# Scattering stage of a graph-and-mixer network: ScalarE's order of work, one later row product, and two transfers on another queue

## The chip, the cores and the metric

The kernel runs on one core of a Trainium2 chip. The metric is device time in microseconds of one execution; lower is better. The core has a TensorE (PE, with its weight loads shown as PEld), a VectorE (DVE), a ScalarE (ACT), a GpSimd (POOL) and a SyncE (SP). SP and POOL issue DMAs here, each on a queue of its own: SP's is q1, the hardware queue, and POOL's is q0, the software queue of the profile. Instructions of an engine run in the order in which they are written; engines wait for each other through semaphores (`wait_ge`).

## The reference, cut to what matters

The network has two blocks on 4096 tokens of 128 features, held as 32 tiles of 128 tokens. The first block is a graph convolution and a slice attention with a mixer; the second a graph attention and a layer of experts. The lines that the edited stage computes are the last matrix product of the slice attention, the residual, the layer normalisation before the graph attention, and the attention's factors:

```python
out = jnp.einsum('bhgc,bhng->bhnc', ot, sw)          # tokens x 512
x = x + (out @ out_w.T + out_b)                       # "scatter": swT x way_back, added to x
xn = (x - mean(x)) / sqrt(var(x) + 1e-5)              # layernorm, into the graph attention
feat_1 = xn @ a[:128]; feat_2 = xn @ a[128:]          # two numbers a token
e = leaky_relu(feat_1 + feat_2.T, 0.2)
U = softmax(where(adj > 0, e, -9e15), axis=1)
```

The kernel takes the softmax apart: exp of the scores is a product of a factor of the row (from feat_1) and one of the column, with another pair of factors where leaky_relu bends. `r_rows` holds the row factors of all 4096 tokens, the same on all 128 partitions; `token` holds column factors.

## The kernel before, in words

The kernel is one program of stages, each an `nc.Block()` in which every engine has its own list; all engines meet at a stage's end. The graph convolution, the slice attention's gathering (`slice_gather`) and its mixer (`mixer`) come first. They leave in DRAM `swT_dram` (the attention weights, transposed, 32 tiles of 128 x 512) and `x_kept` (the tokens x), and in SBUF `way_back` (the 512 x 128 matrix of the way back). The first two groups of swT are already in SBUF (`first_swT`), and the first 12 tiles of x are fetched by the mixer (`x_back[0]`).

The stage of the change is `scatter_and_factors`. It works in NB = 8 groups of 4 tiles (512 tokens). For group g:

- SP (L1188) loads swT of group g, two DMAs of 512 KB, for g = 2 to 7, into one of two buffers; from g = 4 on it waits until the scatter of group g-2 is done, which read that buffer.
- TensorE `scatter(g)` (L1341): 16 products, shown as 32 matmuls of 128x128, into one of two PSUM banks; it waits for the load and for the add of group g-2.
- VectorE `add(g)` (L1265): adds the result to x; for group 0 and group 3 (BACK_FIRST = 12 tiles) it waits for x to be back. Then four `bn_stats` (L1268) and four `bn_aggr` (L1271) for mean and variance.
- POOL (L1200) stores the added x of group g to DRAM (`x_dram`, 256 KB).
- ScalarE `roots(g)` (L1209): the square root of the variance.
- VectorE `invert(g)` (L1277, L1278): its reciprocal, and the shift.
- ScalarE `normalise(g)` (L1215): four activations that normalise x in place. It waits for `invert(g)`, and for the store of group g to have landed, since that reads the same x.
- VectorE `products(g)` (L1287, L1289): x times the two attention rows (`a_rows`), and the sums, `feats`.
- ScalarE `diagonals(g)` (L1224): the identity times feat_1, four tiles, one of two buffers.
- TensorE `products(g)` (L1349): all ones times the diagonals gives feat_1 on all partitions, one of two PSUM banks.
- ScalarE `copy_rows(g)` (L1231): copies that to `r_rows`.

After the last group VectorE takes the maximum over feat_2 (with POOL's `partition_all_reduce`, L1202), ScalarE takes exponentials (L1247, L1251), and the two last row copies follow. `coef` (five numbers of the reference's `temp`, for a sigmoid) is exponentiated at L1241; that is the first Exp of the stage, and the profile shows a table load of ScalarE there.

POOL's list begins with the fetch of the other 20 tiles of x from `x_kept` (L1194, 1280 KB) and of the attention rows (L1195, 128 KB), and then takes the stores. ScalarE's order in turn k is `normalise(k-1)`, `roots(k)`, `diagonals(k-1)`, `copy_rows(k-2)`; VectorE's is `invert(k-1)`, `add(k)`, `products(k-1)`; TensorE's is `scatter(k)`, `products(k-2)`.

Of the kernel before, what the change touches and what calls it, by code (L numbers as in the profile page):

```python
# [22 lines left out]
ACT = mybir.ActivationFunctionType  # L23
# [3 lines left out]
P = 128  # L27
N = 4096
F = 128
NT = N // P  # L30
BANK = 512
NB = N // BANK
# [745 lines left out]
BACK_FIRST = 12  # L778
# [360 lines left out]
def scatter_and_factors(core, st):  # L1139
# [4 lines left out]
    nc, a = core.nc, core.args  # L1144
# [6 lines left out]
    a_rows = st.sb("a_rows", [P, 2, F])  # L1151
# [9 lines left out]
    a_in = st.sem("a_in")  # L1161
# [14 lines left out]
    exped = st.sem("exped")  # L1176
# [4 lines left out]
    with st.block() as block:  # L1181
        @block.sync
        def _(sp):
            for g in range(2, NB):
                if g >= 4:
                    sp.wait_ge(scattered, g - 1)
                for c in range(2):
                    sp.dma_start(swT[:, g % 2, c, :, :, :].rearrange("p q k n -> p q (k n)"),  # L1188
                                 core.swT_dram[4 * g + 2 * c:4 * g + 2 * c + 2].rearrange("q p n -> p q n")).then_inc(swT_in[g % 2], 16)

        @block.gpsimd
        def _(pool):

            pool.dma_start(core.x[:, BACK_FIRST:NT, :], core.x_kept[:, BACK_FIRST:NT, :]).then_inc(core.x_back[1], 16)  # L1194
            pool.dma_start(a_rows[:, :, :].rearrange("p k f -> p (k f)"), a["L1_gnn_a"].partition_broadcast(P)).then_inc(a_in, 16)  # L1195
            for g in range(NB):
                pool.wait_ge(added, g + 1)
                if g >= 2:
                    pool.wait_ge(normed, g - 1)
                pool.dma_start(x_groups[g], core.x[:, 4 * g:4 * g + 4, :]).then_inc(saved[g % 2], 16)  # L1200
            pool.wait_ge(top_ready, 1)
            nc.gpsimd.partition_all_reduce(top_all[:, :], top[:, :], P, RMAX).then_inc(top_ready, 1)  # L1202

        @block.scalar
        def _(act):
            def roots(g):
                tiles = slice(4 * g, 4 * g + 4)
                act.wait_ge(counted, g + 1)
                nc.scalar.activation(root[:, tiles], mv[:, tiles, 1], ACT.Sqrt, bias=eps[:, 0:1]).then_inc(rooted, 1)  # L1209

            def normalise(g):
                act.wait_ge(by_vector, 2 * g + 1)
                act.wait_ge(saved[g % 2], 16 * (g // 2 + 1))
                for t in range(4 * g, 4 * g + 4):
                    ins = nc.scalar.activation(core.x[:, t, :], core.x[:, t, :], ACT.Identity, scale=rstd[:, t:t + 1], bias=shift[:, t:t + 1])  # L1215
                ins.then_inc(normed, 1)

            def diagonals(g):
                act.wait_ge(by_vector, 2 * g + 2)
                if g >= 2:  # L1220
                    act.wait_ge(rows_done, g - 1)
                for q in range(4):
                    t = 4 * g + q
                    ins = nc.scalar.activation(diag[:, g % 2, q * P:(q + 1) * P], core.ident[:, :], ACT.Copy, scale=feats[:, 0, t:t + 1])  # L1224
                ins.then_inc(diag_ready, 1)

            def copy_rows(g):
                act.wait_ge(rows_done, g + 1)

                act.wait_ge(scattered, 2)  # L1230
                nc.scalar.activation(core.r_rows[:, g * BANK:(g + 1) * BANK], rows_ps[:, g % 2, :], ACT.Copy).then_inc(rows_copied, 1)  # L1231

            act.wait_ge(core.coef_in, 16)
            for k in range(NB + 1):
                if k >= 1:
                    normalise(k - 1)
                if k < NB:
                    roots(k)
                if k == NB:

                    nc.scalar.activation(core.coef[:, :], core.coef[:, :], ACT.Exp, scale=-1.0).then_inc(exped, 1)  # L1241
                if k >= 1:
                    diagonals(k - 1)
                if 2 <= k < NB:
                    copy_rows(k - 2)
            act.wait_ge(expo_ready, 1)
            nc.scalar.activation(expo[:, 0:3, :], expo[:, 0:3, :], ACT.Exp).then_inc(exped, 1)  # L1247
            for c in range(2):
                part = core.r_rows[:, c * N // 4:(c + 1) * N // 4]
                act.wait_ge(rows_raised, c + 1)  # L1250
                nc.scalar.activation(part, part, ACT.Exp, scale=SLOPE - 1.0).then_inc(exped, 1)  # L1251
            for g in range(NB - 2, NB):
                copy_rows(g)
            act.wait_ge(exped, 4)
            act.wait_ge(rows_copied, NB)
# [74 lines left out]
        @block.tensor  # L1330
        def _(pe):
            def scatter(g):
                if g < 2:
                    pe.wait_ge(core.first_in[g], 16)
                else:
                    pe.wait_ge(swT_in[g % 2], 32 * (g // 2))
                    pe.wait_ge(added, g - 1)
                for q in range(4):
                    for k in range(4):
                        part = core.first_swT[:, 1 - g, q, k, :] if g < 2 else swT[:, g % 2, q // 2, q % 2, k, :]  # L1340
                        last = nc.tensor.matmul(out_ps[:, g % 2, q, :], part, core.way_back[:, k, :],  # L1341
                                                start=k == 0, stop=k == 3)
                last.then_inc(scattered, 1)

            def products(g):
                pe.wait_ge(diag_ready, g + 1)
                if g >= 2:
                    pe.wait_ge(rows_copied, g - 1)
                nc.tensor.matmul(rows_ps[:, g % 2, :], ones[:, :], diag[:, g % 2, :], start=True, stop=True).then_inc(rows_done, 1)  # L1349

            pe.wait_ge(ones_ready, 1)
            for k in range(NB + 2):
                if k < NB:
                    scatter(k)
                if k >= 2:
                    products(k - 2)


HIGH, LOW, NEG_HIGH, MARK_HIGH = range(4)
# [465 lines left out]
def graph_attention(core):  # L1825
    with core.stage("attn") as st:
        core.weigh = st.sb("weigh", [P, NT, 9], BF16)
        core.token = st.sb("token", [P, NT, 4])
        core.x0 = st.sb("x0", [P, NT])
        core.two = st.sb("two", [P, 2, NT])  # L1830
        core.r = st.sb("r", [P, NT])
        core.top_all = st.sb("top_all", [P, 1])
        with core.stage("scat") as s:
            scatter_and_factors(core, s)
        with core.stage("att") as s:
            core.psum = core.late.ps("psum", [P, NB, BANK])
            expert_weights(core)
            attention_passes(core, s)
# [473 lines left out]
```

## Time and profile before

| | us |
|---|---|
| median of 3 runs (lowest, highest) | 1136.79 (1136.64, 1137.99) |
| the profiled execution's own time | 1133.48 |
| its span, first to last instruction | 1131.7 |
| PE busy over the span | 1004.3 (89%) |
| DVE busy | 776.8 (69%) |
| ACT busy | 584.4 (52%) |
| POOL busy | 29.6 (3%) |
| DMA: 200.76 MB, mean rate | 177 GB/s |

The span is what the trace's instructions cover, and times in the trace count from its start. Busy times are sums over all stages of one execution, so a stage with other limits doesn't show in them; the edited stage is read from its own stretch below. The granted clock is that of TensorE: 1.00 is 2.4 GHz, 0.50 is 1.2 GHz, and its mean over the execution is 0.968.

### The profile page before, as it was taken

The numbers are of one execution on the slowest core, as the hardware profiler recorded it, in microseconds if no ns is written. First come the engines' busy times: TensorE is split into PE (matmuls) and PEld (weight loads), VectorE is DVE, ScalarE is ACT, GpSimd is POOL, SyncE is SP. The second block draws the span as 40 slices with busy tenths as digits, with TensorE's granted clock in tenths as the row PEclk, the third lists the DMA queues.
The fourth block names the chain that finished last, engine by engine and source line by source line (L and its number), as shares of the span: only waits on it lengthen the run. The fifth ranks groups of instructions, "written<-read, shape, count | busy, mean of one in ns | idle before, by whom it ended". The sixth has DMA issues, their size and how long they took to land. (4 is left out here: it accounts for less than half of the span.)

```text
span 1131.7 us, 12066 instructions
## 1 busy us (share of the span) xinstructions
PE 1004.3 (89%) x3980; PEld 504.4 (45%) x3980; DVE 776.8 (69%) x1219; ACT 584.4 (52%) x1057; POOL 29.6 (3%) x46
## 2 busy tenths in 40 slices
PE   1897889999689876859999999899999999999997
PEld 1333333444366656713444443334444444445554
DVE  4333444444599553779998899898876699957742
ACT  4444333222589542575555554546655666545564
POOL 0000000000010011100000000000000020000000
PEclk9899999999899888969999999999999999999999
DMA  8999999996433475400000000000000899447884
GB/s 284 419 421 420 418 418 420 419 393 252 169 112 112 150 273 208 149 10 1 0 1 1 1 1 1 0 1 1 1 0 1 301 184 209 155 148 276 295 313 159
DMA packets 74975, 200.76 MB, mean 177 GB/s; under 512 B 7013, under 2 KB 21253, under 8 KB 66470
## 3 DMA queue, kind: packets, MB, share of 16 engines
q1 hardware_dynamic: 68870, 184.18, 43.1%
q0 software_dynamic: 6048, 15.86, 6.1%
q8 instruction: 30, 0.49, 0.2%
q14 instruction: 27, 0.22, 0.1%
HBM read 140.26 MB, written 17.83 MB: 140 GB/s over the span
## 5 line engine op out<-in xcount | busy, mean ns | idle before, releaser
L1774 PE MATMUL late_psum<-att_z,keep_x 128*128 128x512 f32 x1024 | 455.7, 600 | 15.0 <-DVE att_z L1570 10.2
L1541 ACT ACTIVATE att_z<-rows_r_rows,attn_token 128x2048 f32<-128x2048 f32 x127 | 265.8, 2095 | 194.7 <-PE late_psum L1774 194.7
L1570 DVE SCALAR_TENSOR_TENSOR att_z<-att_z,attn_token,masked_mask 128x2048 f32<-128x2048 f32 x127 | 297.1, 2345 | 42.0 <-ACT att_z L1541 40.8
L1774 PEld LDWEIGHTS late_psum<-att_z,keep_x 128*128 128x128 f32 x1024 | 191.5, 191 | 260.0 <-issue 230.5
L484 PE MATMUL gcn_acc<-gcnp_cols,gcnp_y 128*128 128x512 f32 x480 | 218.4, 613 | 40.7 <-DMA gcnp_cols<-in_adjT 21.2
L484 PEld LDWEIGHTS gcn_acc<-gcnp_cols,gcnp_y 128*128 128x128 f32 x480 | 92.1, 196 | 166.3 <-issue 162.2
L361 ACT ACTIVATE gcnp_rows<-gcnp_rows 128x1344 f32<-128x1344 f32 (+7 forms) x56 | 75.8, 1353 | 149.0 <-DMA gcnp_rows<-in_adj 148.4
L427 DVE TENSOR_SCALAR masked_mask<-gcnp_cols 128x2048 uint8<-128x2048 f32 x64 | 77.1, 1223 | 19.4 <-DMA gcnp_cols<-in_adjT 19.2
L1579 DVE TENSOR_SCALAR att_lower<-att_z,attn_token 128x2048 uint8<-128x2048 f32 x64 | 82.2, 1286 | 6.8 <-DVE att_z L1570 0.5
L2017 ACT ACTIVATE mlp_hT<-late_psum,masked_mask 128x64 f32<-128x64 f32 x256 | 56.2, 329 | 36.6 <-PE late_psum L2153 36.2
L2062 DVE COPY mlp_rows<-late_psum 128x256 f32<-128x256 f32 x64 | 27.1, 423 | 46.1 <-PE late_psum L2144 37.5
L605 ACT ACTIVATE rows_r_rows<-slig_logits,slig_neg_top 128x64 f32<-128x64 f32 x256 | 54.4, 372 | 6.7 <-DVE slig_neg_top L643 6.7
L688 PE MATMUL slig_logits<-keep_wc,rows_r_rows 128*128 128x512 f32 x64 | 32.2, 628 | 3.7 <-ACT rows_r_rows L598 3.7
L412 DVE SCALAR_TENSOR_TENSOR keep_rowsum<-gcnp_part_sum,gcnp_below 128x1 f32<-128x1 f32 x16 | 3.5, 220 | 46.3 <-ACT gcnp_rows L361 46.2
L696 PE MATMUL slig_gath<-rows_r_rows,slice_sw 128*128 128x128 f32 x256 | 32.6, 282 | 2.0 <-DVE slice_sw L652 2.0
L1737 PE MATMUL late_psum<-att_lower,attn_weigh 128*6 128x512 fp8e4 x256 | 33.1, 379 | 0.0
L1737 PE MATMUL late_psum<-masked_mask,attn_weigh 128*3 128x512 fp8e4 x256 | 33.0, 379 | 0.0
L2144 PE MATMUL late_psum<-mlp_picked,mlp_hT 128*64 128x256 f32 x240 | 32.5, 392 | 0.0
L696 PEld LDWEIGHTS slig_gath<-rows_r_rows,slice_sw 128*128 128x128 f32 x256 | 31.2, 198 | 2.7 <-DVE slice_sw L652 2.7
L2144 PE MATMUL late_psum<-mlp_picked,mlp_h0T 128*64 128x256 f32 x224 | 29.5, 384 | 2.2 <-DMA mlp_picked<-masked_mask 1.9
L2153 PE MATMUL late_psum<-keep_ident,mlp_rows 128*128 128x128 f32 x128 | 26.3, 287 | 4.4 <-DVE mlp_rows L2062 4.4
L1349 PE MATMUL scat_rows_ps<-scat_diag,scat_ones 128*128 128x512 f32 x16 | 11.8, 824 | 20.6 <-ACT scat_diag L1224 20.6
(332 smaller groups left out, 872.4 us busy)
## 6 DMA issues: line engine op xcount, KB each, us to landing
gcnp_cols<-in_adjT SPq DMA_DIRECT2D x64, 1024.0 KB, 10.5
mlp_picked<-masked_mask SPq DMA_DIRECT2D x60, 512.0 KB, 3.6
masked_mask<-in_L_ffn_WrT SPq DMA_DIRECT2D x2, 4096.0 KB, 18.5
masked_mask<-masked_mask POOLq DMA_DIRECT2D x2, 4096.0 KB, 39.7
gcnp_rows<-in_adj SPq DMA_DIRECT2D x12, 672.0 KB, 8.8
gcnp_rows<-in_adj SPq DMA_DIRECT2D x8, 928.0 KB, 9.9
gcnp_rows<-in_adj SPq DMA_DIRECT2D x8, 800.0 KB, 11.8
scat_swT<-swT_scratch SPq DMA_DIRECT2D x12, 512.0 KB, 4.9
```

The source lines that it names most:

```text
L361: nc.scalar.activation(rows[:, n % SLOTS, 0:hi - lo], rows[:, n % SLOTS, 0:hi - lo], ACT.Copy, accum_out=part_sum[:, t, k:k + 1]).then_inc ...
L427: nc.vector.tensor_scalar(core.mask[:, t, h * HALF:(h + 1) * HALF], cols[:, 2 * (t % 2) + k, :], 0.0, MARK, ALU.is_gt, ALU.mult).then_inc( ...
L484: last = nc.tensor.matmul(acc[:, c, :], y[:, t % 2, :], cols[:, 2 * (t % 2) + k // 4, (c % 4) * BANK:(c % 4 + 1) * BANK], start=t == 0, st ...
L605: ins = nc.scalar.activation(e[:, b, k * G:(k + 1) * G], logits[:, b, k // H, (k % H) * G:(k % H + 1) * G], ACT.Exp, bias=neg_top[:, b, k: ...
L696: nc.tensor.matmul(gath[:, g, :], sw[:, m % 2, at:at + P], xn[:, m, q, :], start=False, stop=False)
L1541: nc.scalar.activation(z[:, n % RING, :], core.r_rows[:, half * HALF:(half + 1) * HALF], ACT.Relu, scale=core.token[:, j, LOW:LOW + 1], bi ...
L1570: nc.vector.scalar_tensor_tensor(out=zn, in0=zn, scalar=core.token[:, j, HIGH:HIGH + 1], in1=core.mask[:, j, half * HALF:(half + 1) * HALF ...
L1579: nc.vector.tensor_scalar(lower[:, at:at + HALF], z[:, n % RING, :], core.token[:, j, MARK_HIGH:MARK_HIGH + 1], MARK, ALU.is_gt, ALU.mult) ...
L1737: last = nc.tensor.matmul(core.psum[at:at + w.shape[1], SUM_BANKS[half][k // 2], :], w, byte.bitcast(F8), start=False, stop=j == NT - 1)
L1774: last = nc.tensor.matmul(core.psum[:, ACC_BANKS[p][half][k], :], core.x[:, j, :], z[:, n % RING, k * BANK:(k + 1) * BANK], start=j == 0, ...
L2017: ins = nc.scalar.activation(hT[l][:, t % 2, k, part], back_ps[:, l, k * P + s * TOK:k * P + (s + 1) * TOK], ACT.Relu, bias=bias[:, l, k, ...
L2144: ins = mm(layer_ps[s * TOK:(s + 1) * TOK, l, 0:HID], h, weights[:, k * HID:(k + 1) * HID], start=k == 0, stop=k == KH - 1)
```

## The change

The fetch of the 20 tiles of x and of the attention rows moves from POOL's queue to SP's: the rows are its first issue, and the tiles go between the loads of group 2 and of group 3. ScalarE's turn k becomes `normalise(k-1)`, `diagonals(k-2)`, `copy_rows(k-3)`, `roots(k)`; the exponential of `coef` and the diagonals of the last group follow after the loop. TensorE's row product goes from two groups behind the scatter to three. VectorE's list is as it was. Waits and buffers are not changed.

```diff
         @block.sync
         def _(sp):
+            sp.dma_start(a_rows[:, :, :].rearrange("p k f -> p (k f)"), a["L1_gnn_a"].partition_broadcast(P)).then_inc(a_in, 16)
             for g in range(2, NB):
                 if g >= 4:
                     sp.wait_ge(scattered, g - 1)
                 for c in range(2):
                     sp.dma_start(swT[:, g % 2, c, :, :, :].rearrange("p q k n -> p q (k n)"),
                                  core.swT_dram[4 * g + 2 * c:4 * g + 2 * c + 2].rearrange("q p n -> p q n")).then_inc(swT_in[g % 2], 16)
+                if g == 2:
+
+                    sp.dma_start(core.x[:, BACK_FIRST:NT, :], core.x_kept[:, BACK_FIRST:NT, :]).then_inc(core.x_back[1], 16)
 
         @block.gpsimd
         def _(pool):
-
-            pool.dma_start(core.x[:, BACK_FIRST:NT, :], core.x_kept[:, BACK_FIRST:NT, :]).then_inc(core.x_back[1], 16)
-            pool.dma_start(a_rows[:, :, :].rearrange("p k f -> p (k f)"), a["L1_gnn_a"].partition_broadcast(P)).then_inc(a_in, 16)
             for g in range(NB):
...
             for k in range(NB + 1):
                 if k >= 1:
                     normalise(k - 1)
+                if k >= 2:
+                    diagonals(k - 2)
+                if k >= 3:
+                    copy_rows(k - 3)
                 if k < NB:
                     roots(k)
-                if k == NB:
-
-                    nc.scalar.activation(core.coef[:, :], core.coef[:, :], ACT.Exp, scale=-1.0).then_inc(exped, 1)
-                if k >= 1:
-                    diagonals(k - 1)
-                if 2 <= k < NB:
-                    copy_rows(k - 2)
+
+            nc.scalar.activation(core.coef[:, :], core.coef[:, :], ACT.Exp, scale=-1.0).then_inc(exped, 1)
+            diagonals(NB - 1)
             act.wait_ge(expo_ready, 1)
...
             pe.wait_ge(ones_ready, 1)
-            for k in range(NB + 2):
+            for k in range(NB + 3):
                 if k < NB:
                     scatter(k)
-                if k >= 2:
-                    products(k - 2)
+                if k >= 3:
+                    products(k - 3)
```

## Rows read from the trace of the kernel before

**Rows 1.** Stretches: from:to and length, busy by engine (instructions), granted clock, DMA share, GB/s.
```profile
432.20:449.07 16.87, 10.98 (x96) 10.79 (x96) 6.88 (x25) 2.13 (x6) 2.66 (x4) 0.97 0.87 303
449.07:461.72 12.65, 11.20 (x68) 9.53 (x68) 9.21 (x30) 6.60 (x19) 1.50 (x2) 0.77 0.33 108
461.72:485.37 23.65, 15.25 (x105) 12.38 (x104) 18.46 (x58) 13.94 (x40) 3.01 (x4) 1.00 0.43 143
485.37:496.80 11.43, 4.15 (x4) 1.00 (x4) 6.21 (x23) 9.32 (x20) 0.38 (x1) 0.51 0.00 0
```

**Rows 2.** Waits in 430 to 498, total us, times, longest us.
```profile
PEld scat_rows_ps L1349 <- ACT scat_diag L1224: 23.9, 7, 7.1
...
ACT scat_diag L1224 <- DVE scat_feats L1289: 17.9, 8, 2.5
```

**Rows 3.** Timeline of the stage's start: start, us, engine, line, operation [idle before].
```profile
437.51 0.77 POOL L1200 DMA_DIRECT2D x_scratch<-keep_x  x1 [3.71 <-DVE keep_x L1265]
...
439.90 3.74 PE L1341 MATMUL scat_out_ps<-keep_wc,scat_swT 128*128 128x128 f32 x32
...
441.08 0.76 POOL L1200 DMA_DIRECT2D x_scratch<-keep_x  x1 [2.81 <-DVE keep_x L1265]
...
444.86 1.65 ACT L1215 ACTIVATE keep_x<-keep_x,scat_shift,scat_rstd 128x128 f32<-128x128 f32 x4 [5.93 <-DMA x_scratch<-keep_x]
...
449.07 0.17 DVE L1277 RECIPROCAL scat_rstd<-scat_root 128x4 f32<-128x4 f32 x1
```

**Rows 4.** Timeline of the steady part, and one later turn of TensorE.
```profile
457.36 0.69 DVE L1265 TENSOR_TENSOR keep_x<-scat_out_ps,keep_x 128x512 f32<-128x512 f32 x1 [2.49 <-PE scat_out_ps L1341]
...
459.28 1.26 DVE L1287 TENSOR_TENSOR scat_prod<-keep_x,scat_a_rows 128x512 f32<-128x512 f32 x2
...
461.72 0.17 DVE L1277 RECIPROCAL scat_rstd<-scat_root 128x4 f32<-128x4 f32 x1
461.84 1.28 ACT L1224 ACTIVATE scat_diag<-keep_ident,scat_feats 128x128 f32<-128x128 f32 x4 [2.13 <-DVE scat_feats L1289]
...
462.00 0.68 DVE L1265 TENSOR_TENSOR keep_x<-scat_out_ps,keep_x 128x512 f32<-128x512 f32 x1
...
463.50 1.64 ACT L1215 ACTIVATE keep_x<-keep_x,scat_shift,scat_rstd 128x128 f32<-128x128 f32 x4
...
465.04 0.28 ACT L1209 ACTIVATE scat_root<-scat_mv,late_eps 128x4 f32<-128x4 f32 x1
465.17 1.29 DVE L1287 TENSOR_TENSOR scat_prod<-keep_x,scat_a_rows 128x512 f32<-128x512 f32 x2 [1.16 <-ACT keep_x L1215]
...
474.99 0.30 PEld L1349 LDWEIGHTS scat_rows_ps<-scat_diag,scat_ones 128*128 128x128 f32 x2 [1.41 <-ACT scat_diag L1224]
...
475.96 3.73 PE L1341 MATMUL scat_out_ps<-keep_wc,scat_swT 128*128 128x128 f32 x32
```

**Rows 5.** Timeline of the stage's end.
```profile
488.80 1.28 ACT L1241 ACT_TABLE_LOAD   x1
...
491.39 1.28 ACT L1224 ACTIVATE scat_diag<-keep_ident,scat_feats 128x128 f32<-128x128 f32 x4 [1.09 <-DVE scat_feats L1289]
...
492.97 0.29 ACT L1247 ACTIVATE scat_expo<-scat_expo 128x96 f32<-128x96 f32 x1 [0.30 <-DVEq L1309]
...
493.82 2.00 ACT L1251 ACTIVATE rows_r_rows<-rows_r_rows 128x1024 f32<-128x1024 f32 x2 [0.56 <-DVE rows_r_rows L1314]
```

**Rows 6.** DMAs issued at 462.98, 474.81 (alone), 462.19 and 433.67: KB, us to landing.
```profile
x_scratch<-keep_x POOLq DMA_DIRECT2D x1, 256.0 KB, 6.0
...
x_scratch<-keep_x POOLq DMA_DIRECT2D x1, 256.0 KB, 2.7
...
scat_swT<-swT_scratch SPq DMA_DIRECT2D x1, 512.0 KB, 5.9
...
scat_swT<-swT_scratch SPq DMA_DIRECT2D x1, 512.0 KB, 11.7
```

**Rows 7.** The scatter's instructions alone in 452 to 454; columns as in rows 1, PE and PEld only.
```profile
452.00:454.00 2.00, 1.61 (x8) 1.61 (x8) 0.50 0.24 72
```

## The prediction

> **What bounds the kernel now.** The order of reading is: where the edited stage lies and how full its engines are, then who waits for whom in it, then its order in time, then the landings of its DMAs. The table of stretches gives the stage as 432.20 to 496.80, 64.6 of a span of 1131.7 us [rows 1]; all engines meet at its end, so what it loses or gains goes to the end of the kernel in full. It is cut where VectorE starts the reciprocal of groups 1, 3 and 7. In the steady part (461.72 to 485.37, four groups) a group takes 23.65/4 = 5.91 us, yet PE is busy 15.25 of 23.65, DVE 18.46, ACT 13.94, and the DMA engines 0.43. No resource is full, so a loop of waits sets the pace. The waits show it: ScalarE's diagonals wait for VectorE's feature sums 17.9 us in eight times, and TensorE's row product for the diagonals 23.9 in seven, the longest 7.1 [rows 2].
>
> The steady loop, in rows [rows 4]: products of group 2 start 459.28, the feature sums are done and the diagonals start 461.84; behind them on ScalarE come a row copy and then the normalisation of group 3, at 463.50; it ends and VectorE's products of group 3 start at 465.17. So 459.28 to 461.84 is 2.56, to 463.50 is 1.66, to 465.17 is 1.67: 5.89, the period. In it VectorE idles while ScalarE normalises, and ScalarE idles while VectorE multiplies. The normalisation of group 3 needs only the reciprocal at 461.72, so it could have started about 0.3 later, but it stands behind diagonals that wait for VectorE.
>
> The start of the stage is slow for another reason [rows 3]. The store of group 0 is issued at 437.51 and ScalarE, held 5.93 by it, starts to normalise at 444.86, so it landed 7.3 after its issue, where a store with nothing beside it lands in 2.7 [rows 6]. It shares the POOL queue with the 20 tiles of tokens. Because TensorE has the row product of group 0 in front of the scatter of group 3, TensorE stands still from 443.64 (439.90 + 3.74) for the longest wait of [rows 2], 7.1, until about 450.6, and its clock is at 0.50, the 1.2 GHz level, when it resumes [rows 7].
>
> **The change, part by part.** I write R_g for the start of the reciprocal of group g. Before: R1 449.07, R3 461.72, R7 485.37.
>
> (a) ScalarE's order, and the row product one group later. Nothing is added: the same 32 normalisations, 32 diagonals, 8 row copies, 8 products. The order within a turn becomes normalise(g), diagonals(g-1), copy(g-2), root(g+1). VectorE's own work for a group, from starts in the timeline when it is never kept waiting [rows 4]: products to reciprocal 459.28 to 461.72 = 2.44; reciprocal to add 461.72 to 462.00 = 0.28; add to products 457.36 to 459.28 = 1.92. Sum 4.64. Does ScalarE keep up? Its normalisation can start about R+0.30 (0.26 of VectorE work and a semaphore) and takes 1.67, so R+1.97; VectorE comes to its products at R+0.28+1.92 = R+2.20. Cover 0.23. Then diagonals and copy 1.66 and a root of 0.28: ScalarE is through at about R+3.9, and the next reciprocal is at R+4.64. Does TensorE? A row product and a scatter take 474.99 to 475.96+3.73 = 479.69, so 4.70. That is 0.06 more than VectorE, but the first scatters are early and pay it (below). So the period goes from 5.91 to 4.64, VectorE full.
>
> (b) The 20 tiles and the attention rows go from POOL's queue to SP's. SP now issues rows, load 2, the tiles, load 3; two more issues of about 0.45 each delay load 2 a little, which is needed only at 439.90. POOL has 1.1 us less to issue and was idle. The store of group 0 is alone on its queue. Bounds for its landing: 2.7 after issue [rows 6], 440.2; and 444.8 as now. In the steady part the stores issued while loads were in flight took 5.0 or 6.0 (one row of 6.0 stands for three [rows 6]), and in this stretch the engines are full with the same bytes (share 0.87 [rows 1]). I take 5.0: 442.5. Then R1 = 442.5 + (449.07 - 444.86 = 4.21) = 446.7 instead of 449.07. The store of group 1 is issued at 441.08 [rows 3] and by 5.0 to 6.0 lands at 446.1 to 447.1, where it is needed at 447.0. The tiles are needed at the add of group 3, R2+0.28 = 451.6; with two loads of 1 MB and 1.3 MB of tiles in the one queue they come long before. Load 3's second half now lands at 445.3 (433.67 + 11.7 [rows 6]). It stands behind the tiles instead of beside them, the same bytes in all: I leave it at 445.
>
> (c) Chain check, group by group, R2 = 451.3, R3 = 456.0, R4 = 460.6, R5 = 465.3, R6 = 469.9, R7 = 446.7 + 6 x 4.64 = 474.5. Scatter 3: from 445 to 449.2 (needed R2+0.28, 451.6). Diagonals of group g are done at about R(g+1)+3.2; scatter 4 behind the product of group 0 (449.9) ends 454.6; scatter 5 behind product 1 (454.5) ends 459.2, its load issued at 449.2 lands 5.3 to 6.3 later, by 455.5; scatter 6 ends near 464.6 to 465.3 (needed 465.6); scatter 7 ends 469.3 to 470.3 (needed 470.2). All within 0.1 us, with 2 us of lead at the start of it. Stores: issued about R+1.27, needed at next R+0.30, so they may take 3.7, and 0.2 more from the cover. A load is issued about 2.6 before each store; measured pairs had it 1.0 to 1.2 before, and those stores landed 0.6 to 0.9 after the load. A load lands 5.3 to 6.3 after its scatter ends [rows 6], so two or three stores may be late by up to 0.8. I add 0.8 for all of this: R7 = 475.3. Gain to R7: 485.37 - 475.3 = 10.1.
>
> The Trainium skill (DMA: Bandwidth & Descriptors, "Queues, rings and completion order") speaks against part of this: a DMA's semaphore increment is written only after every earlier write of that DMA engine, across its queues. So a queue of its own need not give the store its landing early. The rows agree in kind: the store issued at 462.98 landed 6.0 later, at 469.0, 0.9 behind the load (462.19 + 5.9 = 468.1) [rows 6]. Read strictly, with the tiles and load 3 counted as earlier, the store of group 0 would land where it does now; that is a rival below.
>
> (d) The end. Before, normalise(7) ends at 488.80 where the table load starts [rows 5], so it starts at 487.15 (1.65 each [rows 3]), 1.78 after R7, since diagonals 6 and a copy are ahead; after, at R7+0.30. So products of group 7 and everything behind them come 1.48 earlier. But ScalarE must now put diagonals 6, copy 5, the table load and the exponential of the coefficients between normalise(7) and diagonals 7: 0.30 + 1.67 + 1.66 + 1.28 + 0.3 (taken as the 0.29 of the next exponential) + 1.28 = R7+6.5 [rows 4, 5]. The exponential of the 96 columns started at 492.97, R7+7.60; 1.48 less is R7+6.12, so it is 0.4 late and, 0.29 long, done at R7+6.8. The next on ScalarE needs VectorE's raised rows, at 493.82 before, so R7+6.97. The lateness is hidden. The last copy needs product 7, which takes 2.1 at the slow clock behind diagonals 7, R7+8.6, and the copies come at 495.8 - 485.37 - 1.48 = R7+8.9. Tail gain 1.48 (upper bound; if 0.4 shows, 1.1).
>
> Sum: 10.1 + 1.5 = 11.6 us, rounded down for the tail to 11.5. On the profiled execution 1133.5 becomes 1122.0; its span is 1131.7, 1.8 less than its time. The median of the runs is 1136.8, 3.3 above that execution, and nothing in the change touches that: 1125.3.
>
> **Rivals.**
> 1. Stores become the wait. Two groups then take 1.27 + L + 0.04 + 1.64 + 0.03 + 2.44 = L + 5.4, with L the landing time: L = 5.0 gives 5.2 a group, L = 6.0 gives 5.7. For: every store in company took this. Against: the load is now issued 1.5 us earlier relative to the store. R7 = 446.7 + 31.2 to 34.2 = 477.9 to 480.9; gain 7.5 to 4.5, plus 1.5: 1127.8 to 1130.8.
> 2. The queue move gives nothing (the rule above): group 0 is normalised at 444.86 and only order counts. R7 = 449.07 + 27.84 = 476.9, gain 8.5 + 1.5 = 10.0; less (c)'s 0.8, 9.2: 1127.6.
> 3. The order doesn't do what it says: the round trip remains at 5.91. Only the missing pause of TensorE, the start and the tail count: R7 = 446.7 + 6 x 5.91 = 482.2, gain 3.2 + 1.5: 1132.1. Against: nothing in ScalarE's new order waits for this group's sums ahead of the next normalisation.
> 4. Better: the first store lands as a lone one, 440.2, and VectorE is ready for products 0 at 442.0. R1 = 444.5, but scatter and load allow R7 no earlier than about 472.9. Gain 12.5 + 1.5 = 14: 1122.8.
> 5. Slower: TensorE stays at 1.2 GHz through groups 3 to 7. At 0.50 eight scatter matmuls lie 0.21 apart [rows 7], so 32 take 6.9, and with the row product (4.15/2 = 2.1 at 0.51 [rows 1]) a group takes about 9, over VectorE's 4.64. Scatter 3 from 445 ends at 452, scatter 7 at 488, R7 = 492.4: 7 later, less 1.5, so 1142. In general the change loses from a mean period of (485.37 + 1.48 - 446.7)/6 = 6.7 on. For: the clock did fall while TensorE stood still for 7 us. Against: the longest pause becomes about 1.4 us, and even before, the clock came back within one scatter.
>
> **How the numbers follow.** Forecast 0.55, rival 1 0.22 (mostly its milder end), rival 2 0.08, rival 3 0.05, rival 4 0.05, rival 5 0.02, and 0.03 for an unseen cost that cancels the gain. The range holding 8 in 10 goes from 1122.6 to 1130.8: rival 4's end below, rival 1's above. A measurement of this kernel tells 0.2%, 2.3 us, from no change. Rivals 1 to 4 are all over it. Faster 0.95, same 0.02, slower 0.03.
>
> **What would show it.** In the changed trace: reciprocals of groups 2 to 7 4.6 to 4.9 apart; DVE over 95% busy there; the wait of diagonals for feature sums near nothing except for group 7; products starting directly behind the aggregates (if they wait for the normalisation, which waits for a store, rival 1); the first normalisation at 442 to 443.5 (if 444.8, rival 2); clock 1.0 from group 3 to 7; the stage 52 to 54 us long. I am wrong if the period stays above 5.2, or if a stage outside this one changes by over 1 us.

## The result and the profile after

The changed kernel takes 1128.79 us (median of 5 runs, 1125.03 to 1129.26) against 1136.64 (5 runs of the kernel before, the three of the table above among them); the ratio is 0.9919, 95% interval 0.9900 to 0.9937. That is 7.9 us less, where 11.5 were forecast: 1125.3, with a range of 1122.6 to 1130.8. Two later sets of the same kernel gave 0.9910 (0.9894 to 0.9926) and 0.9922 (0.9906 to 0.9937).

The profiled execution took 1125.03, its span is 1123.2. The stage has fallen from 64.6 [rows 1] to 57.5 us; ahead of it are 432.17 (432.20 before), behind it 633.5 (634.9 before), in which nothing was changed. So 7.1 of the 8.5 us by which the spans differ lie in the stage. The other 1.4 are more than the 1 us that the prediction allowed outside the stage, but they are within what differs from one execution to the next: what lies behind the stage took 633.5, 638.0 and 634.0 in three profiles of the changed kernel, and 632.2 to 638.0 over all thirteen of this text. The first view is the table of stretches, cut where those of [rows 1] are cut: stage start, reciprocal of group 1, of group 3, of group 7, stage end.

```profile
432.17:449.76 17.59, 16.48 (x128) 16.10 (x128) 6.88 (x26) 2.13 (x6) 1.56 (x2) 0.89 0.77 292
449.76:459.87 10.11, 6.84 (x36) 5.55 (x37) 9.11 (x29) 6.49 (x19) 1.50 (x2) 0.83 0.47 157
459.87:479.61 19.74, 15.07 (x105) 11.89 (x103) 18.22 (x57) 13.94 (x40) 3.00 (x4) 1.00 0.48 160
479.61:489.66 10.05, 4.15 (x4) 1.01 (x4) 6.22 (x23) 9.09 (x20) 0.38 (x1) 0.54 0.00 0
```

Against [rows 1]: the start is 0.7 longer, not shorter; groups 1 to 3 take 10.1 instead of 12.7; four steady groups 19.74 instead of 23.65, with DVE busy 92% instead of 78%; the end 10.05 instead of 11.43. The engines do the same work. The waits of the stage, in the columns of [rows 2]:

```profile
PEld scat_rows_ps L1350 <- ACT scat_diag L1225: 14.3, 4, 4.3
ACT keep_x L1216 <- DMA x_scratch<-keep_x: 11.2, 4, 5.1
...
DVE scat_prod L1288 <- ACT keep_x L1216: 6.9, 4, 3.6
...
PE scat_out_ps L1342 <- DMA scat_swT<-swT_scratch: 2.1, 2, 1.5
```

The wait of diagonals for feature sums, 17.9 us in [rows 2], is gone from the list. In its place ScalarE waits 11.2 us in four times for a store to land. The timeline shows each: the number in brackets is the idle time of the engine.

```profile
432.54 9.07 PE L1342 MATMUL scat_out_ps<-keep_wc,rows_r_rows 128*128 128x128 f32 x64 [1.73 <-DVE scat_ones L1293]
...
439.06 0.80 POOL L1201 DMA_DIRECT2D x_scratch<-keep_x  x1 [24.07 <-DVE keep_x L1266]
...
445.54 1.65 ACT L1216 ACTIVATE keep_x<-keep_x,scat_shift,scat_rstd 128x128 f32<-128x128 f32 x4 [5.07 <-DMA x_scratch<-keep_x]
...
449.76 0.17 DVE L1278 RECIPROCAL scat_rstd<-scat_root 128x4 f32<-128x4 f32 x1
...
454.39 0.17 DVE L1278 RECIPROCAL scat_rstd<-scat_root 128x4 f32<-128x4 f32 x1
...
455.72 1.65 ACT L1216 ACTIVATE keep_x<-keep_x,scat_shift,scat_rstd 128x128 f32<-128x128 f32 x4 [2.56 <-DMA x_scratch<-keep_x]
457.41 1.29 DVE L1288 TENSOR_TENSOR scat_prod<-keep_x,scat_a_rows 128x512 f32<-128x512 f32 x2 [0.72 <-ACT keep_x L1216]
...
465.98 1.65 ACT L1216 ACTIVATE keep_x<-keep_x,scat_shift,scat_rstd 128x128 f32<-128x128 f32 x4 [2.23 <-DMA x_scratch<-keep_x]
...
470.83 1.65 ACT L1216 ACTIVATE keep_x<-keep_x,scat_shift,scat_rstd 128x128 f32<-128x128 f32 x4 [1.36 <-DMA x_scratch<-keep_x]
...
479.61 0.17 DVE L1278 RECIPROCAL scat_rstd<-scat_root 128x4 f32<-128x4 f32 x1
```

Where no store is late, two reciprocals lie 4.63 apart (449.76 to 454.39), as forecast. Behind 454.39 the normalisation would start at 454.79; it starts 0.9 later, VectorE stands 0.72 in front of its products, and the next reciprocal comes after 5.48. The first line shows something else: the scatters of groups 0 and 1 took 9.07 us, 7.41 before. The granted clock was 0.50, the 1.2 GHz level, in 432 to 436; before, it was 1.00 from 432 on.

### The profile page after: what moved, and what is told of

Read it like the earlier page. It is cut to its first block and busy times, and to the rows that moved or that the text cites. A ratio compares the mean times of both kernels' runs of the same rounds, so it can differ in the third digit from the quotient of the medians.

```text
span 1123.2 us, 12066 instructions
## 1 busy us (share of the span) xinstructions
PE 1001.8 (89%) x3980; PEld 503.1 (45%) x3980; DVE 776.3 (69%) x1219; ACT 583.9 (52%) x1057; POOL 27.8 (2%) x44
## 5 line engine op out<-in xcount | busy, mean ns | idle before, releaser
L420 DVE TENSOR_SCALAR gcnp_y<-keep_x,gcnp_mean,gcnp_scale 128x127 f32<-128x127 f32 x32 | 11.1, 347 | 21.8 <-PE gcn_acc L484 20.7
```

## The experiments

Eleven runs were made, in three sets, each with its own runs of the kernel before: median 1135.39 for order_only, queue_only, store_not_waited and changed_again, 1135.41 for changed_third, ring_again and ring_tiles_on_pool, 1136.42 for the others. Differences below are against the median of the same set. The numbers of each profile are measured from the stage's start (the memset of eps on VectorE). "Six groups" is from the reciprocal of group 1 to that of group 7, and "tail" from there to the stage's end.

| kernel | median us | ratio (95%) | group 0, 1 scatters | group 1's reciprocal | six groups | tail |
|---|---|---|---|---|---|---|
| before | 1136.64 | 1 | 7.41 | 16.79 | 36.30 | 11.43 |
| changed | 1128.79 | 0.9919 (0.9900-0.9937) | 9.07 | 17.59 | 29.85 | 10.05 |
| changed_again | 1126.89 | 0.9910 (0.9894-0.9926) | 7.41 | 16.22 | 28.46 | 10.05 |
| changed_third | 1126.90 | 0.9922 (0.9906-0.9937) | 9.04 | 17.67 | 29.53 | 10.05 |
| order_only | 1127.32 | 0.9927 (0.9912-0.9943) | 9.23 | 17.46 | 29.20 | 10.06 |
| queue_only | 1136.33 | 1.0008 (0.9998-1.0018) | 9.04 | 17.68 | 37.11 | 11.42 |
| scalar_order_only | 1142.98 | 1.0058 (1.0037-1.0079) | 7.41 | 16.30 | 46.77 | 10.1 |
| product_later_only | 1136.10 | 0.9996 (0.9983-1.0009) | 9.04 | 17.68 | 35.35 | 11.43 |
| store_not_waited | 1121.59 | 0.9876 (0.9859-0.9894) | 9.04 | 13.81 | 27.80 | 10.05 |
| tiles_held | 1127.71 | 0.9923 (0.9899-0.9947) | 9.04 | 14.95 | 32.32 | 10.06 |
| ring_for_stores | 1121.49 | 0.9889 (0.9863-0.9916) | 10.31 | 15.09 | 28.27 | 10.05 |
| ring_again | 1122.15 | 0.9887 (0.9865-0.9908) | 9.04 | 13.81 | 28.28 | 10.05 |
| ring_tiles_on_pool | 1122.19 | 0.9883 (0.9866-0.9899) | 9.09 | 13.87 | 28.26 | 10.05 |

### The two halves of the change

**order_only**: the changed kernel with the two transfers back at the head of POOL's list.

```diff
         def _(sp):
-            sp.dma_start(a_rows...)                    # attention rows
...
-                if g == 2:
-                    sp.dma_start(core.x[:, BACK_FIRST:NT, :], ...)
...
         def _(pool):
+            pool.dma_start(core.x[:, BACK_FIRST:NT, :], ...)
+            pool.dma_start(a_rows...)
```

> ScalarE's new order and the later row product, with the tiles and rows left on POOL's queue. Theory (the order is nearly the whole gain, the queue move little): the store of group 0 lands at 444.8 as before, reciprocals of groups 1 to 7 lie about 5.0 apart as in the changed kernel (4.98), the tail is 10.0 after the last one; 7 to 9 us under before. Rival (both parts matter): tokens on POOL's queue hold the stores back in every group, spacing 5.5 or more, gain under 5.

8.1 us under before, the same as the changed kernel. **queue_only** is the reverse edit on the kernel before.

> The tiles and rows on SP's queue, with ScalarE's and TensorE's old orders. Theory: spacing stays 5.9 and the tail 11.4; the first normalisation starts at 445 to 445.5 as in the changed kernel, so the time is that of before within 1.5 us. Rival (the queue move frees the first store, and the changed kernel only lost it to a late scatter 0): normalisation of group 0 at 442 to 443.5, 2 to 3 us under before.

0.9 over before, interval 0.9998 to 1.0018: no gain. Its six groups take 37.11 against 36.30; the difference lies between the reciprocals of groups 2 and 3 (8.04 against 7.22), where scatter 3 takes 5.75 instead of 4.93, at half clock for longer. The two rows are the normalisations of group 0 in the two, first order_only, then queue_only.

```profile
446.35 1.65 ACT L1215 ACTIVATE keep_x<-keep_x,scat_shift,scat_rstd 128x128 f32<-128x128 f32 x4 [4.79 <-DMA x_scratch<-keep_x]
```

```profile
445.91 1.65 ACT L1216 ACTIVATE keep_x<-keep_x,scat_shift,scat_rstd 128x128 f32<-128x128 f32 x4 [5.18 <-DMA x_scratch<-keep_x]
```

That is 13.25 and 13.47 after the respective stage start (433.10, 432.44). With the tiles on POOL's queue (the first) the store is no later. The rival expectations of both runs, that the tiles' queue holds the store back, fall.

**changed_again** and **changed_third** are the changed kernel unedited.

> The changed kernel once more. It separates what repeats from what belongs to one execution: if the half clock in the scatter of group 0 (9.07 us for groups 0 and 1 instead of 7.41) is chance, it is absent here and the first add comes at 4.3 after the stage's start; if the change causes it, it repeats. Time 1125 to 1129 either way.

> The changed kernel, as the partner of the ring on one chip: ratio 0.991 to 0.992, R1 at 16 to 17.7 after the stage's start, the next six groups in 28.5 to 29.9.

The half clock in the first scatter was absent in the one and present in the other, so one execution differs from the next by 1.6 us there. Executions with the same clock there can be compared for the queue. At full clock the first normalisation comes 12.58 after the stage's start with the tiles on POOL's queue (before), and 12.01 and 12.08 on SP's (changed_again, scalar_order_only); with the clock at half for a part, 13.25 and 13.46 on POOL's (order_only, product_later_only), and 13.37 to 13.47 on SP's (the changed kernel, changed_third, queue_only). That is 0.5 for SP's queue in the one case and nothing in the other, where the prediction had 2.4.

### The two halves of the order

**scalar_order_only**: TensorE's product back to two groups behind.

```diff
-            for k in range(NB + 3):
+            for k in range(NB + 2):
                 if k < NB:
                     scatter(k)
-                if k >= 3:
-                    products(k - 3)
+                if k >= 2:
+                    products(k - 2)
```

> ScalarE's new order and the queue move, with TensorE's row product as before, two groups behind the scatter. Theory (both halves are needed): diagonals of a group come about 3.3 after the next reciprocal, then TensorE's 4.7 for a product and a scatter, then VectorE's add, statistics and products: two groups take 12.4, spacing 6.2, so 1 to 2 us over the changed order's gain is lost in every group and the time is that of before or above. Rival (the row product's place is free): spacing 4.98 as in the changed kernel.

6.6 us slower than before, so both halves are needed; but the spacing is 7.8, not 6.2. In the timeline of scalar_order_only one pair of groups, reciprocals 466.68 to 482.84:

```profile
466.68 0.17 DVE L1278 RECIPROCAL scat_rstd<-scat_root 128x4 f32<-128x4 f32 x1
...
468.42 1.65 ACT L1216 ACTIVATE keep_x<-keep_x,scat_shift,scat_rstd 128x128 f32<-128x128 f32 x4 [3.75 <-DMA x_scratch<-keep_x]
...
471.29 2.07 PE L1350 MATMUL scat_rows_ps<-scat_diag,scat_ones 128*128 128x512 f32 x2 [4.58 <-ACT scat_diag L1225]
...
473.15 5.29 PE L1342 MATMUL scat_out_ps<-keep_wc,scat_swT 128*128 128x128 f32 x32
...
478.49 0.69 DVE L1266 TENSOR_TENSOR keep_x<-scat_out_ps,keep_x 128x512 f32<-128x512 f32 x1 [5.56 <-PE scat_out_ps L1342]
...
482.84 0.17 DVE L1278 RECIPROCAL scat_rstd<-scat_root 128x4 f32<-128x4 f32 x1
```

It takes 16.16, where 12.4 was expected. TensorE's product and scatter take 471.29 to 478.44 = 7.15 instead of 4.70, since the clock is 0.50 in 470 to 476 after a wait of 4.58 for the diagonals; and the normalisation waits for a store, 1.34 late (468.42 instead of 466.68 + 0.40). 12.4 + 2.45 + 1.34 = 16.2. The chain was right; the clock and the store were forgotten in it. (The profile is of the execution that took 1149.05: its stage is 73.2 long, 8.6 over before, where the medians differ by 6.6, so a median execution has somewhat less than 7.8 a group.) So the loss of rival 5, a clock at 0.50 in the scatters, does exist where a product stands in front of the next scatter.

**product_later_only** is TensorE's half of the diff on the kernel before.

> The kernel before with only TensorE's row product one group later. Theory: spacing stays 5.9 in the steady part, since ScalarE's order makes the round trip; TensorE no longer stands still before the scatter of group 3, so the first reciprocals come closer together, 0 to 1.5 us under before. Rival (ScalarE's row copy, which comes early in its turn, now waits for a product behind the next scatter): spacing over 6, slower than before by 1 us or more.

0.3 under before with an interval over both signs. The six groups take 35.35, 5.9 each; 0.95 less than before, from the pause ahead of scatter 3. That pause cost VectorE little: before, it spent 7.22 between the reciprocals of groups 2 and 3 and now 5.92, but the neighbours gave 0.3 back.

### The stores

**store_not_waited**: the stores read a constant tile `still`, so the tokens may be overwritten at once. The traffic is the same, but the kernel leaves the tokens out of what it stores.

```diff
+    still = st.sb("still", [P, 4, F])
...
-                pool.dma_start(x_groups[g], core.x[:, 4 * g:4 * g + 4, :])...
+                pool.dma_start(x_groups[g], still[:, :, :])...
...
             def normalise(g):
                 act.wait_ge(by_vector, 2 * g + 1)
-                act.wait_ge(saved[g % 2], 16 * (g // 2 + 1))
...
+            own(nc.vector.memset(still[:, :, :], 0.5))
```

> The changed kernel, but each store reads a constant tile instead of the tokens, so that ScalarE has no store to wait for; the stored tokens are left out of the result. The traffic is the same. Theory (stores' landings are what keeps the spacing at 4.98 and the start late): the spacing is 4.64 from group 1 on, or 4.7 where the load of a group binds, and the first normalisation starts within 0.2 of its reciprocal; 5 to 7 us under the changed kernel. Rival (the loads of swT, or TensorE's clock, take over): spacing 4.9 or more, gain under 4.

5.3 us under changed_again, on the same chip. Its first normalisation and the reciprocals of groups 1, 2 and 7:

```profile
442.25 1.65 ACT L1216 ACTIVATE keep_x<-keep_x,scat_shift,scat_rstd 128x128 f32<-128x128 f32 x4 [0.44 <-DVE scat_shift L1279]
...
447.28 0.17 DVE L1278 RECIPROCAL scat_rstd<-scat_root 128x4 f32<-128x4 f32 x1
...
451.91 0.17 DVE L1278 RECIPROCAL scat_rstd<-scat_root 128x4 f32<-128x4 f32 x1
...
475.08 0.17 DVE L1278 RECIPROCAL scat_rstd<-scat_root 128x4 f32<-128x4 f32 x1
```

475.08 - 447.28 = 27.80, six times 4.63. TensorE still waits for two loads, 1.32 before 447.77 and 0.49 before 461.84, but neither reaches VectorE, and the clock is 1.00 in the whole of the six groups. So the excess over 4.64 a group in the changed kernel is the waiting for stores.

**tiles_held**: the 20 tiles are issued behind load 3, and only when store 0 has landed.

```diff
-                if g == 2:
+                if g == 3:
+                    sp.wait_ge(saved[0], 16)
                     sp.dma_start(core.x[:, BACK_FIRST:NT, :], ...)
```

> The changed kernel, but SP issues the 20 tiles only behind load 3 and when the store of group 0 has landed. Theory (the store lands late because 1.3 MB of tiles are moved in front of it or beside it): the landing falls from 6.4 to 6.7 after issue to 3.5 to 4.5, group 0 is normalised 2 to 3 us earlier, the kernel 1.5 to 3 us under the changed one. Rival (a store lands with whatever transfer is in flight, here load 3): still 5.5 or more, no gain.

The landings of the stores of groups 0 and 1, issued at 439.97 and 443.55, and their normalisations:

```profile
x_scratch<-keep_x POOLq DMA_DIRECT2D x1, 256.0 KB, 3.8
...
x_scratch<-keep_x POOLq DMA_DIRECT2D x1, 256.0 KB, 7.8
```

```profile
443.83 1.65 ACT L1216 ACTIVATE keep_x<-keep_x,scat_shift,scat_rstd 128x128 f32<-128x128 f32 x4 [2.45 <-DMA x_scratch<-keep_x]
...
451.43 1.65 ACT L1216 ACTIVATE keep_x<-keep_x,scat_shift,scat_rstd 128x128 f32<-128x128 f32 x4 [5.75 <-DMA x_scratch<-keep_x]
```

Half of the theory holds: without the tiles beside it the store of group 0 lands in 3.8 instead of 6.4, and group 1's reciprocal comes 2.6 earlier. The gain forecast for the kernel doesn't come: the tiles now run beside the store of group 1, which takes 7.8, and the six groups take 32.3. The same bytes delay one store or the other; the ratio is that of the changed kernel.

**ring_for_stores**, **ring_again**: the version that the experiments point to. The add writes into a ring of two group buffers, the stores read it, ScalarE normalises out of it into `core.x`; a store has a whole turn more to land.

```diff
+    ring = st.sb("ring", [P, 2, 4 * F])
...
-                if g >= 2:
-                    pool.wait_ge(normed, g - 1)
-                pool.dma_start(x_groups[g], core.x[:, 4 * g:4 * g + 4, :])...
+                pool.dma_start(x_groups[g], ring[:, g % 2, :]...)
...
             def normalise(g):
-                act.wait_ge(saved[g % 2], 16 * (g // 2 + 1))
-                    ... nc.scalar.activation(core.x[:, t, :], core.x[:, t, :], ...)
+                    ... nc.scalar.activation(core.x[:, t, :], ring[:, g % 2, tile t], ...)
...
+            for k in range(2):
+                act.wait_ge(saved[k], 16 * NB // 2)
...
             def add(g):
+                if g >= 2:
+                    dve.wait_ge(saved[g % 2], 16 * (g // 2))
-                nc.vector.tensor_tensor(xg[:, g, :], out_ps..., xg[:, g, :], ALU.add)
+                nc.vector.tensor_tensor(ring[:, g % 2, :], out_ps..., xg[:, g, :], ALU.add)
...
-                    ins = nc.vector.bn_stats(core.stats[:, t, :], core.x[:, t, :])
+                    ins = nc.vector.bn_stats(core.stats[:, t, :], ring[:, g % 2, tile t])
```

> The changed kernel with the sum of residual and scatter written to a ring of two group buffers; stores read the ring, ScalarE normalises from the ring into the tokens, and VectorE's add of group g waits for the store of group g-2. Nothing is left out. Theory (only the landing of the stores kept the spacing at 4.98): spacing 4.64, first normalisation at once, stage 51 to 52 us, 5 us under the changed kernel, like the run that stored a constant. Rival (the wait comes back at the add, since a store in company lands 5 to 6.7 after issue): spacing stays over 4.8.

> The ring kernel beside the changed kernel on one chip. Theory: the waits for stores cost the changed kernel 3 to 5 us, so the ring's ratio to before is 0.987 to 0.989 and the changed kernel's 0.991 to 0.992. Rival: the ring's lead was one chip's scatter, and the two medians are within 1.5 us.

1121.49 and 1122.15 us. On one chip with changed_third (1126.90) the ring's interval, 0.9865 to 0.9908, and the changed kernel's, 0.9906 to 0.9937, all but part: 4.8 us by the medians. Its stretches (first set), as in the first fence above but with the six groups in one:

```profile
432.85:447.94 15.09, 14.71 (x105) 14.72 (x106) 6.77 (x26) 2.24 (x6) 1.55 (x2) 0.78 0.73 270
447.94:476.21 28.27, 23.76 (x165) 18.87 (x163) 27.13 (x85) 20.43 (x59) 4.50 (x6) 1.00 0.60 205
476.21:486.26 10.05, 4.15 (x4) 1.00 (x4) 6.22 (x23) 9.09 (x20) 0.38 (x1) 0.53 0.00 0
```

VectorE is busy 27.13 of 28.27: it is now the bound. The first of the six groups takes 5.05 in all three ring profiles, the add of group 2 starting 0.4 late. The profile ascribes the idle time to no other engine. It is not the store of group 0, for which this add waits: in ring_again that had landed at 445.3 (issued at 439.02, 6.3), and the add starts at 446.64. The cause stays open. With this, and the slow first scatters of that profile (10.31), the stage of ring_for_stores is 53.4 long where 51 to 52 were expected.

**ring_tiles_on_pool** puts tiles and rows back on POOL's queue in the ring kernel.

> The ring kernel with tiles and rows back on POOL's queue. Theory (which queue carries the tiles is of no account): the same as the ring within 1 us. Rival (stores queued behind the tiles on POOL's queue are late, and the add of group 2 now waits for the store of group 0): R2 comes 1 us or more later than in the ring.

1122.19 against 1122.15, group 2's reciprocal at 5.04 behind group 1's in both. No difference, for the second time.

## Why the prediction was right or wrong

The direction and its cause were right, and the time is in the range; the forecast gain, 11.5, is 1.46 times the measured 7.9. The nearest of the stated times is rival 2's, 1127.6: the three medians of the changed kernel are 1128.79, 1126.89 and 1126.90. Of the signs, the reciprocals where no store is late and the vanished wait came as written; a stage of 52 to 54 (57.5), VectorE over 95% busy (92% in the four steady groups) and a first normalisation at 442 to 443.5 (445.54) did not. By its steps, with the forecast from the stage's start: 14.4 to the reciprocal of group 1, 28.6 for six groups, 9.9 for the tail, 53.0 in all. The changed kernel's three profiles have 17.59, 16.22, 17.67; 29.85, 28.46, 29.53; and 10.05 each; in all 57.5, 54.7, 57.3.

**(a) The order: right.** 4.64 as the sum of VectorE's starts was exact where nothing else interfered (4.63, store_not_waited). The normalisation starts 0.40 behind its reciprocal and not 0.30, which leaves 0.13 of the cover of 0.23 and costs nothing by itself. The gain needs both edits. That the row product must move was not weighed as a question of its own; scalar_order_only shows that it decides the sign.

**(b) The queue move: the step that failed.** It was priced at 2.4 us (store 0 landing after 5.0, at 442.5). It is worth nothing that these runs can tell (1.0008; 1126.89 with it against 1127.32 without, changed_again and order_only; 0.9887 against 0.9883 with the ring). The store is held up by the bytes in flight, whichever queue carries them: 6.4 after issue in the changed kernel, 3.8 when the tiles are held. The 5.0 came from the steady part, where a load of 1 MB runs beside the store. Here 3.5 MB had been issued since the stage's start, and 2.25 MB of them, the tiles and load 3, had not landed when the store was issued. The row for this place, 7.3 [rows 3], was the better guide, as rival 2 had it. Rival 2's outcome came, but not by its reason. The strict reading of the Trainium skill's rule (DMA: Bandwidth & Descriptors, "Queues, rings and completion order") is not what happened: in changed_again store 0 had landed by 446.23, while the second half of load 3, issued 2.9 before it, landed only at 448.4:

```profile
446.23 1.65 ACT L1216 ACTIVATE keep_x<-keep_x,scat_shift,scat_rstd 128x128 f32<-128x128 f32 x4 [5.36 <-DMA x_scratch<-keep_x]
...
448.50 5.47 PE L1342 MATMUL scat_out_ps<-keep_wc,scat_swT 128*128 128x128 f32 x32 [2.92 <-DMA scat_swT<-swT_scratch]
```

So the increment did not wait for all transfers issued earlier; whether it waited for the writes that its own DMA engines had begun, these runs don't tell.

**(b), a second miss: the clock of the first scatter.** The profile of before had it at 1.00 and 7.41 us; ten of the thirteen profiles have it at 0.50 for a part, 9.0 to 10.3 us. It isn't the change: product_later_only, whose instructions up to that point are those of before, has 9.04. So a term of 1.6 us was read from an execution of the rarer kind. It explains why the two profiles differ by less than forecast. Of the medians it explains hardly anything, if the kernel before has the slow start as often as the others. An estimate on that assumption: with 17.68 for its start (product_later_only, the same instructions up to there) its stage is 17.68 + 36.30 + 11.43 = 65.4, and the changed kernel's 57.5 and 57.3 with the same clock are 7.9 and 8.1 shorter; the medians differ by 7.9, 8.5 and 8.5. There the start gains 0.1 where 2.4 were forecast, and that is the queue move alone. The kernel before was profiled once, at full clock, so this isn't shown directly.

**(c) The allowance for stores: right in kind, small in size.** 0.8 was set against 2.0, 0.6 and 1.7 measured (29.85, 28.46, 29.53 less 27.84). Rival 1, in a mild form, is in all three profiles: one to three stores late behind that of group 0, by 0.2 to 1.5 us each (normalisation minus reciprocal, less 0.40), 4.74 to 4.98 a group and not its 5.2 to 5.7. Scatters kept their lead, as the chain check had it: VectorE's add waits for TensorE in groups 0 and 1 alone. Two things were missed there without harm. TensorE waits 3.4 for the diagonals of group 0 and runs scatter 4 partly at half clock, but ends it before the add (459.39, the add of group 4 follows the reciprocal at 459.87). And load 3 can be later than the 445 of the forecast: in changed_again scatter 3 waits 2.92 for it and takes 5.47, the clock at 0.50 from 450 on, and still ends at 453.97, before the reciprocal of group 2 at 455.07.

**(d) The tail: right.** 1.38 gained for 1.48 forecast; the coefficients' exponential and the diagonals are hidden as worked out. **Rival 3** (round trip stays) and **rival 4** (lone landing) are out; **rival 5** did not occur in the changed kernel, whose four steady groups run at 1.00.

From forecast to the profiled execution, then: 11.5 less 3.2 for the start (1.6 of it the clock, the rest the landing), less 1.2 for the stores, less 0.1 for the tail gives 7.0, the stage's 7.1.

## What to carry to other kernels

When a round trip between two engines sets the pace, put the work that needs the other's newest result behind the work that needs only its previous one, and move every consumer downstream by the same number of turns; a half of that edit can be slower than none. Then look at what the old wait was hiding: here it hid the landing of stores, and a buffer of their own was worth another 4.8 us, while moving or holding the transfers beside them was worth nothing. Price a DMA's landing from a row with the same bytes in flight, and take a start-up term from more than one profile.

## What the runs showed of the hardware

The same 256 KB store landed 2.7 us after issue with nothing beside it, 3.8 beside the rest of load 3 (tiles_held), 5.6 to 7.3 where the stage had issued 3.5 MB ahead of it (twelve profiles), and 7.8 beside the tiles and a load (tiles_held). With the tiles on POOL's queue the twelve have 6.1 to 7.3, with the tiles on SP's 5.6 to 6.8. And the granted clock in the first 64 matmuls, behind the same work of TensorE, was 1.00 in three executions and 0.50 for a part in ten.
